# The second group's output product of h, moved from behind the first gates into the second group's values

## The edit

The second group's `h_out(1)` stood in the next step, behind `attn_gates` of group 0 and `h_gates` of group 1, right ahead of the second group's `transpose_attn`. It now stands in its own step, behind the first group's `transpose_attn` and ahead of the last three pairs of the second group's values. In the last step, where it stood behind the loop, it moves too. What is computed and the number of instructions are the same.

```diff
                 if t >= 1:
                     attn_gates(ka, t, 0)
                     h_gates(t, 1)
-                    h_out(1)
                     transpose_attn(kb - 2, 1)
...
                 tail_values(kb, 1)
                 values(1, (3,))
                 transpose_attn(ka, 0)
+                h_out(1)
                 values(1, (2, 1, 0)).then_inc(s_vl, 1)
-            h_out(1)
             transpose_attn(TURNS - 1, 1)
```

## The program it belongs to

```python
def attend(h):
    q = h @ Wq.T
    scores = jnp.einsum('bc,bsc->bs', q, context)
    alpha = jax.nn.softmax(scores, axis=-1)
    ctx = jnp.einsum('bs,bsc->bc', alpha, context)
    return jnp.tanh(jnp.concatenate([ctx, h], axis=-1) @ Wout.T + b_out)

def step(carry, x_t):
    h, c, attn = carry
    inp = jnp.concatenate([x_t, attn], axis=-1)
    gates = inp @ W_ih.T + b_ih + h @ W_hh.T + b_hh
    i, f, g, o = jnp.split(gates, 4, axis=-1)
    c = jax.nn.sigmoid(f) * c + jax.nn.sigmoid(i) * jnp.tanh(g)
    h = jax.nn.sigmoid(o) * jnp.tanh(c)
    out = attn_out = attend(h)
    return ((h, c, attn_out), out)
```

## Baseline

| | |
|---|---|
| median of 3 runs | 1158.39 us (1156.64 to 1160.64) |
| the profiled execution | 1157.72 us, span 1155.9 us |
| granted TensorE clock | 0.999 of full speed |
| TensorE matmuls busy | 1100.6 us, 95% of the span |
| VectorE busy | 768.4 us, 66% |
| ScalarE busy | 532.2 us, 46% |
| chain that ended last, by engine | PE 75%, DVE 14%, ACT 6%, issue 4%, DMA 1% |

### One profiled run, no edit

How to read it: one execution, slowest core, us unless ns; L and a number is a source line. 1 busy time by engine, 2 the same in 40 slices (tenths; PEclk the granted TensorE clock), 3 DMA queues, 4 the chain that set the end, 5 groups by cost and what they waited for, 6 DMA issues and landing times.

```text
span 1155.9 us, 71788 instructions
## 1 busy us (share of the span) xinstructions
PE 1100.6 (95%) x31688; PEld 794.3 (69%) x31688; DVE 768.4 (66%) x3540; ACT 532.2 (46%) x1933; POOL 235.0 (20%) x584
## 2 busy tenths in 40 slices
PE   5999999999999999999999999999999999989998
PEld 2677777777777777777777777777777777754443
DVE  3566666666666666666666666656666666669998
ACT  1344444444444444444444444444444444449887
POOL 1001111111011111110111111111111111029997
PEclk9999999999999999999999999999999999999999
DMA  6111111111111111111111111111111111101222
GB/s 236 56 49 45 50 46 47 45 50 46 47 46 49 43 51 45 50 43 50 45 45 48 45 49 50 43 45 44 51 48 45 50 48 45 31 24 55 74 74 73
DMA packets 80601, 61.52 MB, mean 53 GB/s; under 512 B 9249, under 2 KB 75042, under 8 KB 79778
## 3 DMA queue, kind: packets, MB, share of 16 engines
q1 hardware_dynamic: 79712, 55.49, 15.7%
q10 hardware_dynamic: 578, 1.44, 0.4%
HBM read 35.92 MB, written 20.97 MB: 49 GB/s over the span
## 4 chain that ended last, share of the span: by engine, by line
PE 75%; DVE 14%; ACT 6%; issue 4%; DMA 1%; SPq 0%; POOL 0%; DVEq 0%
PE bank L883 16%; PE bank L858 14%; PE bank L960 9%; PE bank L876 7%; PE bank L778 7%; PE bank L839 7%; PE bank L846 4%; ACT tg L457 3%; DVE aw L620 3%; ACT tc L470 3%; DVE terms L612 3%; PE bank L892 3%; DVE hT L627 2%; DVE h L624 2%; DVE tg L615 2%
## 5 line engine op out<-in xcount | busy, mean ns | idle before, releaser
L858 PE MATMUL bank<-keys,hT 128*8 128x154 f32 (+3 forms) x8192 | 336.1, 295 | 17.2 <-DVE hT L627 12.6
L883 PE MATMUL bank<-vals,aw 128*8 128x128 f32 (+3 forms) x8192 | 297.7, 273 | 1.5 <-issue 1.2
L858 PEld LDWEIGHTS bank<-keys,hT 128*8 128x8 f32 (+3 forms) x8192 | 186.9, 89 | 107.5 <-DVE hT L627 69.4
L883 PEld LDWEIGHTS bank<-vals,aw 128*8 128x8 f32 (+3 forms) x8192 | 201.8, 89 | 5.8 <-issue 4.0
L450 ACT ACTIVATE expo<-masked,neg_max 128x154 f32<-128x154 f32 x256 | 108.8, 425 | 199.8 <-DVE neg_max L607 199.8
L612 DVE SCALAR_TENSOR_TENSOR terms<-tg 128x64 f32<-128x64 f32 x256 | 57.6, 225 | 135.2 <-ACT tg L457 135.0
L474 ACT COPY vs<-bank 128x128 f32<-128x128 f32 x256 | 67.9, 265 | 152.8 <-PE bank L883 152.8
L631 DVE TENSOR_REDUCE den<-expo 128x1 f32<-128x154 f32 x256 | 79.0, 308 | 63.0 <-ACT expo L450 63.0
L381 POOL TENSOR_TENSOR zsum<-zsum,z 128x128 f32<-128x128 f32 x63 | 28.7, 455 | 421.1 <-DVE z L657 421.1
L876 PE MATMUL bank<-tails,aw 128*8 128x128 f32 x2048 | 104.0, 274 | 10.6 <-DVE aw L620 0.2
L960 PE MATMUL bank<-zT,ew 128*128 128x512 f32 (+2 forms) x260 | 113.5, 588 | 0.4 <-DVE acc L735 0.2
(11 more groups left out here) (103 smaller groups left out, 1728.2 us busy)
## 6 DMA issues: line engine op xcount, KB each, us to landing
x_gate_rows<-x_rows SPq DMA_DIRECT2D x128, 128.0 KB, 2.0
x_gates<-x_gate_rows SPq DMA_DIRECT2D x256, 64.0 KB, 2.1
ctx_attn<-in_ctx_dup SPq DMA_DIRECT2D x4, 1024.0 KB, 13.2
xb<-in_x_tbd SPq DMA_DIRECT2D x64, 64.0 KB, 2.9
xo<-in_x_tbd SPq DMA_DIRECT2D x16, 256.0 KB, 2.7
out<-res SPq DMA_DIRECT2D x16, 256.0 KB, 2.0
xa<-in_x_tbd SPq DMA_DIRECT2D x63, 64.0 KB, 2.8
wf<-in_w_gates ACTq DMA_DIRECT2D x1, 832.0 KB, 10.7
```

The source lines that it names most:

```text
L858: last = mm(ps_row[g][rows_of(j, width), :], pair_of(hT[g], j * NP + i, i), keys[:, g * J * NP + j * NP + i, :], start=(i == NP - 1), stop ...
L883: last = mm(ps_val[g][rows_of(j, width), :], pair_of(aw[g], j * NP + i, i), vals[:, g * J * NP + j * NP + i, :], start=False, stop=(i == 0 ...
```

## Timing with the edit

The kernel now needs 0.87% more time.

| | before | changed |
|---|---|---|
| median of 8 runs each | 1159.47 us (1154.96 to 1161.96) | 1168.55 us (1165.43 to 1174.88) |
| the profiled execution: span | 1155.9 us | 1167.0 us |
| TensorE matmuls busy | 1100.6 us, 95% | 1111.1 us, 95% |
| VectorE, ScalarE busy | 768.4, 532.2 us | 768.7, 532.7 us |
| granted TensorE clock | 0.999 | 0.999 |

The ratio is 1.0087, 95% interval 1.0072 to 1.0102: the changed kernel is 10.1 us slower (8.3 to 11.8 us). The ratio is estimated from all the runs, here and in the experiments; the two medians alone lie 9.1 us apart.

The account below looks back on a forecast made before the run. The prediction took one loop through both groups on TensorE to bound every step; 127 steps times 0.06 us for the moved product, 7.6 us, added to 1158.4 us gave 1166 us, with a range of 1160 to 1173 us.

Parts of the forecast that it names:

- the loop through the second group sets the pace: Every step: one loop through both groups on TensorE bounds the kernel; TensorE idles 0.18 us for hT before the second group's scores.
- what delays the end of its values is paid in full: Second group's values: a delay of their end, not given back before the selection product, is paid in every step.
- 8 matmuls of 32 columns cost 0.06 us in the values: New place, ahead of the last 24 values, without a gap: the moved product costs 0.06 us, perhaps up to 0.13 us.
- the old place was free: Ahead of the second group's selection product, 504.05 to 504.18 us: the product filled a wait for ScalarE's copy; removal wins nothing.
- The sum: Whole kernel: 127 steps times 0.06 us is 7.6 us, giving 1166.0 us; at 0.13 us a step 1174.9 us.
- The strongest rival of the prediction: Old place: removal gives back 0.13 us against 0.06 us added, ending at 1149.5 us; chance of faster by over 0.3%: 0.08.

## Afterwards

### Why the prediction was right, and where its sum was short

The main cause: the moved product costs 0.06 to 0.07 us in each of 127 steps, because it stands where TensorE has no gap and the second group's values end later by it, while its old place cost nothing. That is some 8.3 us of the measured 10.1 us.

- That the loop through the second group sets the pace, and what delays the end of its values is paid in full: held. From the gates behind the values to the second group's next scores it is 3.44 us with and without the change; the step as a whole went from 7.59 to 7.66 us, and steps with a transpose of z from 7.65 to 7.71 us.
- That 8 matmuls of 32 columns cost 0.06 us in the values, and not 0.13: held. They start at 508.03 and the values go on at 508.09 us. With the product computed at both places the kernel took 10.7 us more (7.5 to 13.7) and its step was that of the changed kernel, 7.66 and 7.71 us, so the addition alone makes the cost. The Trainium skill, in "TensorE: Matmul & The Clock Gate", section on the back-to-back issue gap, gives an isolated matmul of up to 64 columns a floor of about 25 ns; by that 8 of them would be 0.2 us, an estimate. The trace has these 8, in four column tiles of 32, in 0.06 us, and it decides.
- That the old place was free, as TensorE waited there for ScalarE's copy: held on the path. The selection product starts 0.57 us behind the gates with one product in front of it, with none (0.56 us), and with two (0.57 us).
- That a place with a gap costs the path nothing was not in the prediction, but follows from it: with the product in TensorE's wait for the placed weights the usual step stayed at 7.59 and 7.65 us. The kernel still took 4.5 us more (2.9 to 6.3); this kernel also writes the product to another PSUM bank, but with only that bank changed the time was as before (ratio 0.9982 to 1.0008), so it was not the bank. With that bank and the product at its new place in the values the step was 7.66 and 7.71 us and the kernel took 9.2 us more (7.2 to 11.2), so being early is not what lengthens the step.
- The term that was missing: the forecast was 7.6 us and 10.1 us were measured. The sum took 0.06 us a step where it was 0.065, which is 0.7 us, and it had no term for the long waits of TensorE that fall on single steps. These add 9.3 us to the trace before and 11.2 us to the one after, between 100 and 980 us. All 229 of them over 0.15 us, in the eight kernels traced, fall on the same 9 of every 256 places in the count of TensorE's instructions, and its instructions come in transfers of 256: they come at the border of two transfers, and not at the product. The runs that left the usual step alone moved them too: without the product the kernel took 5.2 us less (3.3 to 7.1), with it twice at its old place 5.0 us more (3.3 to 6.9), and their traces have 3.0 us less and 6.5 us more of long waits. They are 1.9 us of the 10.1 us by one pair of traces, which with the 8.3 us of the longer step makes 10.2 us; how much it is over all executions is open, as one kernel's waits differ by some microseconds between them.
- The strongest rival of the prediction, that the selection product was held by the product in front of it, so that removing the product would give back 0.13 us a step and end at 1149.5 us, did not come: leaving it out altogether left the usual step as it was.

### What to carry to other kernels

Before moving work off a place, look at what starts behind it: where the next link starts one hand-over behind another engine's end, the work sits in that engine's shadow and is free. In the kernel before, ScalarE's copy ended at 504.13 us and the selection product started at 504.18 us. Price the new place by the distance from the start of a like group to the start of the next one in the same stretch, not by the records' durations: here 0.06 us against 0.24 us. And judge a change of some 5 us in such a kernel by the commonest step as well as by the total, since the waits in single steps move it too.

### What the runs showed of the hardware

- TensorE's instructions come by DMA while it runs. The page of the kernel before has in its queues

```profile
q8 instruction: 249, 4.08, 1.5%
```

  which is 16.4 KB a transfer. Without the product there are 2048 instructions fewer, and with it computed at its new and again at its old place 2048 more:

```profile
q8 instruction: 241, 3.95, 1.4%
...
q8 instruction: 257, 4.21, 1.5%
```

  These are 8 transfers fewer and 8 more, so 256 instructions each. The Trainium skill states in "Advanced Engine Details and Errata", section on the ISA cache, that a line of it is 16 KB or 256 instructions; the trace agrees.
- TensorE stops now and then at the border of two such transfers. Count its matmuls, its weight loads and the separate semaphore records of its sequencer in order of time. The waits of over 0.15 us between 100 and 980 us, 229 of them in the eight kernels traced and 23 in the kernel before, then all fall on the same 9 neighbouring places of every 256. All of them end 2.2 to 3.1 us after a transfer has started, while transfers start some 4.0 us apart. One such wait, with the product in TensorE's wait for the placed weights, ended at 501.53 us; the transfer had started at 498.97 us, 2.6 us ahead. Most borders pass without a wait: there are some 220 of them in that stretch. No run changed the transfers themselves, so what makes one late stays open.
- The count of instructions does not settle how long these waits are: the kernel with the product at both places had 2048 more and the one with it twice at the old place 2032 more, and they had 9.9 us of the waits against 15.8 us. Why one order has more of them than another stays open.
